# A perceiver block: GpSimd's band constants built behind the context rows, the context's power taken per pair, the feed-forward weights loaded with the last fill

### Which function is being tuned?

```python
def layer_norm(x, g, b):
    mu = jnp.mean(x, axis=-1, keepdims=True)
    var = jnp.mean((x - mu) ** 2, axis=-1, keepdims=True)
    return (x - mu) * jax.lax.rsqrt(var + EPS) * g + b
# cross attention: x is the context, latents the normalised block input
xn = layer_norm(x, g1, b1)
ln_lat = layer_norm(latents, g2, b2)
q = ln_lat @ Wq
kv = jnp.concatenate([xn, ln_lat], axis=1) @ Wkv
weight = jnp.einsum('bhld,bhnd->bhln', q * scale, k * scale)
weight = softmax(jnp.where(full_mask, weight, neg))
out = jnp.einsum('bhln,bhnd->bhld', weight, v)
...
# the whole
x = x + xattn(ctx_1024, _layernorm(x), mask, g1, b1, g2, b2, Wq, Wkv, Wout)
x = x + attn(_layernorm(x), Wq, bq, Wk, bk, Wv, bv, Wo, bo)   # |i - j| <= 16, 16 heads
x = x + ffn(_layernorm(x), router_weight, w1, w2)             # 8 experts, the best 2
```

### Which lines change?

Four things. (1) GpSimd builds the constants of the local attention's band, `identb` and `tri` behind the loop over the context rather than ahead of it; the scratch of the band lies in other columns of `reg`. (2) The power -0.5 of the context's variances is taken inside the loop over pairs, on the two columns of the pair, where it was one operation on all 16 columns per batch. (3) The load of the feed-forward weights no longer waits for the slabs of all batches, only for the last fill; the wait for the slabs stands ahead of the local attention's weights. (4) VectorE takes the moments of batch 3 two fills earlier.

```diff
@@ sync
-            sp.wait_ge(s["slab_free"], B + 2)
             sp.wait_ge(s["fill"], N_FILL)
             sp.dma_start(wide, w12).then_inc(s["w_in"], 16)
...
+            sp.wait_ge(s["slab_free"], B + 2)
             sp.dma_start(rw_s, rw).then_inc(s["late_in"], 16)
@@ gpsimd, ahead of the loop over batches
-            wide_band = zcflat[:, 0:160].bitcast(BF16)
-            link(pool.memset(wide_band, 0.0))
...
-            link(pool.affine_select(out=tri[:], in_=tri[:], compare_op=ALU.is_gt, fill=0.0, base=0,
-                                    pattern=[[1, E], [-1, E]], channel_multiplier=0))
             pool.wait_ge(s["mb_done"], 2)
@@ gpsimd, per batch
-                    pool.tensor_tensor(var, var, neghalf[:, 0:NC], ALU.pow).then_inc(s["ctx_rs"], 1)
-                    pool.wait_ge(s["ctx_rs"], 7 * b + 7)
-                    pool.sem_inc(s["passed_pool"], 1)
                     with pool.Fori(0, n) as i:
...
+                        two = rs[:].rearrange("p s (i c) -> p s i c", c=2)[:, par, bass.ds(i, 1), :].rearrange("p o c -> p (o c)")
+                        pool.tensor_tensor(two, two, neghalf[:, 0:2], ALU.pow).then_inc(s["z_full"], 1)
...
-                        pool.wait_ge(s["z_full"], 3 * u + 2)
+                        pool.wait_ge(s["z_full"], 4 * u + 3)
...
@@ gpsimd, behind the loop, ahead of the wait for the feed-forward weights
+            wide_band = reg[:, 5832:5912].bitcast(BF16)
+            link(pool.memset(wide_band, 0.0))
...
+            link(pool.affine_select(out=tri[:], in_=tri[:], compare_op=ALU.is_gt, fill=0.0, base=0,
+                                    pattern=[[1, E], [-1, E]], channel_multiplier=0))
@@ vector
-            after = {T_WQ: 0, T_LT - 1: 1, T_QQ + 5: 2, T_QQ + 12: 3}
+            after = {T_WQ: 0, T_LT - 1: 1, T_QQ + 5: 2, T_QQ + 10: 3}
```

More of the change, by code:

```diff
@@ L339, in _ @@
             pool.tensor_tensor(zl[:, :, 1, :], xn[:], zl[:, :, 0, :], ALU.subtract).then_inc(s["lat_ready"], 1)
-            wide_band = zcflat[:, 0:160].bitcast(BF16)
+            pool.wait_ge(s["mb_done"], 2)
+            number, before, pairs, pairs_before = counts(pool)
+            with pool.Fori(0, B // 2) as half:
+                for par in range(2):
+                    b = 2 * half + par
+                    n, off = pairs(b), pairs_before(b)
+                    even, odd = [[st[:, par, :, 3 * k + f] for f in range(3)] for k in range(2)]
+                    mean, diff, var = mv[:, par, :, 0], mv[:, par, :, 1], rs[:, par, :]
+                    pool.wait_ge(s["ctx_bn"], off + n)
+                    pool.sem_inc(s["passed_pool"], 1)
+                    pool.tensor_tensor(diff, even[1], odd[1], ALU.subtract).then_inc(s["ctx_rs"], 1)
+                    pool.tensor_tensor(mean, even[1], odd[1], ALU.add).then_inc(s["ctx_rs"], 1)
+                    pool.tensor_tensor(var, even[2], odd[2], ALU.add).then_inc(s["ctx_rs"], 1)
+                    pool.wait_ge(s["ctx_rs"], 6 * b + 3)
+                    pool.tensor_tensor(diff, diff, diff, ALU.mult).then_inc(s["ctx_rs"], 1)
+                    pool.tensor_scalar(var, var, 1.0 / D, EPS, ALU.mult, ALU.add)
+                    pool.wait_ge(s["ctx_rs"], 6 * b + 4)
+                    pool.sem_inc(s["passed_pool"], 1)
+                    pool.tensor_scalar(diff, diff, 0.25, None, ALU.mult).then_inc(s["ctx_rs"], 1)
+                    pool.tensor_scalar(mean, mean, 0.5, None, ALU.mult)
+                    pool.wait_ge(s["ctx_rs"], 6 * b + 5)
+                    pool.tensor_tensor(var, var, diff, ALU.add).then_inc(s["ctx_rs"], 1)
+                    pool.wait_ge(s["ctx_rs"], 6 * b + 6)
+                    pool.sem_inc(s["passed_pool"], 1)
+                    with pool.Fori(0, n) as i:
+                        rows = raw_pairs[:, par, bass.ds(i, 1), :, :].rearrange("p o c k -> p (o c) k")
+                        u = off + i
+                        hi, lo = [zc_pairs[:, bass.ds(u, 1), :, k, :].rearrange("p o c k -> p (o c) k") for k in range(2)]
+                        two = rs[:].rearrange("p s (i c) -> p s i c", c=2)[:, par, bass.ds(i, 1), :].rearrange("p o c -> p (o c)")
+                        pool.tensor_tensor(two, two, neghalf[:, 0:2], ALU.pow).then_inc(s["z_full"], 1)
+                        mean, scale = [v.rearrange("p s (i c) -> p s i c", c=2)[:, par, bass.ds(i, 1), :]
+                                       .rearrange("p o c -> p (o c)")[:, :, None].broadcast_to([128, 2, 127])
+                                       for v in (mv[:, :, :, 0], rs[:])]
+                        pool.tensor_tensor(rows[:, :, 0:127], rows[:, :, 0:127], mean, ALU.subtract
+                                           ).then_inc(s["z_full"], 1)
+                        pool.tensor_copy(rows[:, :, 127], last_row[:, bass.ds(NP * b + NP - 1 - i, 1), :]
+                                         .rearrange("p o c -> p (o c)")).then_inc(s["z_full"], 1)
+                        pool.wait_ge(s["z_full"], 4 * u + 3)
+                        pool.sem_inc(s["passed_pool"], 1)
+                        pool.tensor_tensor(rows[:, :, 0:127], rows[:, :, 0:127], scale, ALU.mult
+                                           ).then_inc(s["z_full"], 1)
+                        pool.wait_ge(s["z_full"], 4 * u + 4)
+                        pool.tensor_copy(hi, rows).then_inc(s["z_hi"], 1)
+                        pool.wait_ge(s["z_hi"], u + 1)
+                        pool.tensor_tensor(lo, rows, hi, ALU.subtract).then_inc(s["z_ready"], 1)
+                    pool.wait_ge(s["z_ready"], off + n)
+                    pool.sem_inc(s["slab_free"], 1)
```

### What does the profiler show before the change?

The page is one execution under the profiler, slowest core; times in us unless marked ns, Lnnn a source line. Parts: engine busy times, 40 slices in busy tenths (PEclk is TensorE's granted clock), DMA queues, the critical chain, the costliest instruction groups (busy, mean ns, idle before and its releaser), DMA issues.

```text
span 288.0 us, 6890 instructions
## 1 busy us (share of the span) xinstructions
PE 242.4 (84%) x2127; PEld 132.6 (46%) x2127; DVE 213.6 (74%) x369; ACT 129.9 (45%) x210; POOL 131.7 (46%) x207
## 2 busy tenths in 40 slices
PE   6879885867875899999999999999889775599994
PEld 3644332434342335457444634455357563343553
DVE  5788699997999966755773665647586886569984
ACT  2576855002020266554645545454444566325540
POOL 3758778760993154534435455354510400104541
PEclk9999999555555699999999999999999999559998
DMA  5600110017000011000000000000000000000000
GB/s 161 206 2 1 36 36 3 0 25 281 0 2 0 2 31 21 1 3 2 0 0 0 0 0 0 2 0 2 0 1 3 2 5 2 0 0 2 0 3 36
DMA packets 5705, 6.31 MB, mean 22 GB/s; under 512 B 1584, under 2 KB 4784, under 8 KB 5552
## 3 DMA queue, kind: packets, MB, share of 16 engines
q1 hardware_dynamic: 5536, 5.98, 6.6%
q10 hardware_dynamic: 144, 0.00, 0.0%
HBM read 5.65 MB, written 0.26 MB: 21 GB/s over the span
## 4 chain that ended last, share of the span: by engine, by line
PE 35%; DVE 28%; issue 15%; POOL 11%; ACT 4%; DMA 3%; DVEq 2%; POOLq 1%; SPq 1%; ACTq 0%
DVE reg L1404 5%; POOL reg L437 4%; DVE qq L1323 4%; PE ps L548 4%; PE ps L647 3%; PE ps L549 3%; PE ps L550 3%; PE ps L694 3%; DVE reg L1433 3%; PE ps L736 3%; PE ps L738 3%; PE ps L737 3%; DVE reg L1439 2%; PE ps L711 2%; DMA xs<-in_x 2%
## 5 line engine op out<-in xcount | busy, mean ns | idle before, releaser
L437 POOL CAST reg<-reg 128x512 f16<-128x512 f32 x64 | 50.9, 796 | 65.1 <-PE ps L738 53.2
L1433 DVE TENSOR_TENSOR reg<-reg 128x512 f16<-128x512 f32 x64 | 44.3, 701 | 34.5 <-POOL reg L437 34.5
L1071 ACT ACTIVATE reg<-ps,reg 128x512 f32<-128x512 f32 x48 | 31.6, 686 | 23.1 <-DVE reg L1433 17.4
L647 PE MATMUL ps<-zcT,qq 128*128 x96 | 24.1, 414 | 12.1 <-DVE reg L1404 7.0
L1404 DVE TENSOR_REDUCE reg<-ps 128x1024 f32 x24 | 28.2, 1218 | 2.8 <-PE ps L647 2.2
L1018 ACT ACTIVATE reg<-ps 128x512 f32<-128x512 f32 (+2 forms) x18 | 11.6, 665 | 40.7 <-PE ps L616 33.6
L1076 ACT ACTIVATE reg<-ps 128x1024 f16<-128x1024 f32 x16 | 16.4, 1024 | 17.6 <-PE ps L694 15.0
L1439 DVE SCALAR_TENSOR_TENSOR reg<-ps,reg 128x1024 f16<-128x1024 f32 x16 | 19.5, 1220 | 5.9 <-ACT reg L1076 5.9
L647 PEld LDWEIGHTS ps<-zcT,qq 128*128 128x128 f16 x96 | 10.9, 133 | 24.1 <-DVE reg L1404 13.2
L1018 ACT ACTIVATE qq<-ps 32x144 f32<-32x144 f32 (+7 forms) x38 | 15.2, 418 | 14.4 <-PE ps L786 3.7
L1031 ACT ACTIVATE qq<-ps,level 128x1024 f16<-128x1024 f32 x16 | 17.8, 1114 | 6.8 <-PE ps L550 6.8
(11 more groups left out here) (250 smaller groups left out, 547.2 us busy)
## 6 DMA issues: line engine op xcount, KB each, us to landing
reg<-in_L_ffn_w SPq DMA_DIRECT2D x1, 2112.0 KB, 8.2
raw<-in_ctx SPq DMA_DIRECT2D x6, 128.0 KB, 2.2
reg<-in_L_xattn_Wkv SPq DMA_DIRECT2D x2, 256.0 KB, 4.9
reg<-in_L_xattn_Wq SPq DMA_DIRECT2D x1, 512.0 KB, 6.1
reg<-in_L_xattn_Wkv SPq DMA_DIRECT2D x1, 512.0 KB, 7.0
wo_s<-in_L_xattn_Wout SPq DMA_DIRECT2D x1, 512.0 KB, 8.2
xs<-in_x SPq DMA_DIRECT2D x1, 256.0 KB, 5.1
qq<-reg SPq DMA_DIRECT2D x16, 4.0 KB, 1.8
```

The source lines that it names most:

```text
L437: pool.tensor_copy(ph[:, k, :], p32[:, k, :]).then_inc(s["p_hi"], 1)
L647: mm = pe.matmul(bank[:, m * 256:m * 256 + 256], query(4 * k + 2 * j + m, 0), keys, start=m == 0, stop=m == 1, skip_group_check=True)
L1071: act.activation(p32[:, k, :], ps[:, k, :], ACT.Exp, bias=bias, scale=XSCALE).then_inc(s["exp_done"], 1)
L1433: dve.tensor_tensor(pl[:, k, :], p32[:, k, :], ph[:, k, :], ALU.subtract).then_inc(s["p_ready"], 1)
```

### How fast was the old version?

| What | Number |
|---|---|
| time, median of 3 runs | 290.31 us (290.19 to 291.06) |
| the profiled execution, its own time | 290.07 us |
| its span | 288.0 us |
| VectorE busy, 15 to 36 us, 36 to 48 us | 16.35 of 21, 11.82 of 12 |
| VectorE busy, 48 to 64, 64 to 72, 72 to 88, 88 to 100 us | 15.11 of 16, 6.40 of 8, 15.28 of 16, 11.22 of 12 |
| GpSimd busy in the same four stretches | 12.37, 0.10, 15.46, 2.14 |
| TensorE's granted clock in them, and from 100 us on | 0.57, 0.50, 0.50, 0.58; 0.96 |
| feed-forward weights (2112 KB), from issue to landing | 8.2 us |
| context rows, per pair (128 KB) | 2.2 us |

### What did the forecast say?

Up to 100 us VectorE was taken to bound the kernel, GpSimd mattering only through slab release and holding up small VectorE operations. Terms -2.3 - 2.4 + 1.0 + 1.0 = -2.7 us; forecast 287.7 us, range 285.8 to 289.8.

### What happened to the run time?

The edit saved 1.4% of the run time.

The changed kernel takes 286.26 us (median of 6 executions, 285.00 to 287.27), the kernel before 290.25 us in the same comparison: a ratio of 0.986, 95% interval 0.9827 to 0.9892, which is 3.1 to 5.0 us less. The profiled executions stand closer together: 287.09 us after (span 285.0) against 290.07 us (span 288.0), 3.0 us less, at a mean granted clock of 0.888 and 0.889.

The account below looks back on a forecast made before the run.

Parts of the forecast that it names:

- The terms of the sum: Whole kernel: -2.3 - 2.4 + 1.0 + 1.0 = -2.7 us; the rest of GpSimd's gain off the path.
- The wait for the slab: VectorE's wait at 34.42 us for batch 2's rows, behind GpSimd's batch 0: the whole 2.28 us goes.
- Constants and power: GpSimd's work up to batch 0's release: 3.6 us and 2.1 us less, so batch 2's rows come 5.7 us earlier.
- Batch 2's shifts: VectorE's small operations at 84.58 us, held by GpSimd's conversions and `pick`: freed, about 2.4 us gained.
- Batch 0's shifts: VectorE's small operations at about 57 us would meet GpSimd's conversions: 1.0 us more.
- Batch 1's shifts: VectorE's small operations at about 66 us would meet GpSimd's conversions: 1.0 us more beyond 1.44 us of slack.
- The way to end slower: Shifts of batches 0 and 1 each held near 4 us, only 1.44 us slack: about 291.4 us; slower 0.06.

### Why was the prediction right in direction and range, and where its terms were off?

The kernel went from 290.25 to 286.26 us, 4.0 us less (3.1 to 5.0); 287.7 us had been forecast, in a range of 285.8 to 289.8. Two things made it faster. GpSimd released the slab of batch 0 early enough that VectorE no longer waited for the rows of batch 2 (2.28 us before, nothing after), and GpSimd's conversions moved off the softmax shifts of batch 2 (2.50 us), onto those of batch 1, where they cost less (1.69 us). Each of these small VectorE operations takes about 0.2 us by itself and up to 3.06 us while a long GpSimd operation runs; such a one is called held. From the profiled pair: -2.80 in the fills, -0.67 in the maxima, +0.47 behind them, -3.0 us in all. What lies behind the maxima took 189.99 to 190.86 us in the eight kernels that were traced, so 0.47 us there is within what varies. (The terms of the sum, -2.7 us, give 287.6 us from 290.31, not 287.7.)

- **The wait for the slab goes, 2.3 us: as forecast.** VectorE's first reduction starts 2.80 us earlier. How much the new order gains depends on when the fills begin. The three kernels with the old order of GpSimd's work began the reduction at 48.84, 48.43 and 48.56 us although the last run of fills in front of the wait began at 24.44, 25.17 and 25.50 us: a late start is swallowed by the wait. In the five with earlier context work the reduction follows the start of that run after 21.29 us (21.86 in one), so a late start is passed on (46.04 to 46.77 us). The means are 48.61 and 46.43 us, 2.2 us apart; from equal starts at 24.4 us it would be 3.1 us, 0.8 us more than the wait, mainly because the moments of batches 2 and 3 lost gaps of their own. VectorE's moments of batch 3 were taken two fills earlier in all five; that part was not tested alone.
- **Which part removes it: either.** Constants and power were added up as 5.7 us; batch 0 came 7.4 us earlier (29.90 to 22.49 us), since idle time in front of its first operation (2.12 to 0.90 us) and behind the power (0.45 us to nothing) went as well, all of it for only 2.3 us of wait. With the constants put back in front of the context VectorE still did not wait, and with the power taken per batch again neither. Past the end of the wait, a faster GpSimd bought nothing in the fills beyond the gaps named above.
- **Batch 2's shifts are freed, 2.4 us: as forecast.** 2.50 us in the trace. That the shifts are on the path was tested in the kernel before: with only the fill of `pick` moved ahead of the conversions, the long tensor_scalar fell from 3.06 to 1.32 us, the maxima by 1.80 us and the time by 0.1 to 1.8 us (290.55 to 289.03 us).
- **Batch 0's shifts cost 1.0 us more: wrong, 0.11 us.** The conversions were put at 57 us, which was right (57.16), and the chain "about 57 us"; it ran from 56.00 to 57.97 us, and of the conversions only the first met it, at its last operation (0.81 us for 0.19). The other half of the miss is that this chain was no free one in the kernel before, as the forecast took it to be: GpSimd's last work on the context held it (1.89 us from first to last, 1.97 after the change, 1.1 undisturbed). With the conversions held back, the stretch over batch 0's shifts took 11.15 us, against 11.74 before and 11.85 after. One hold took the place of another. With the constants in front of the context again, the conversions started at 54.93 us and this stretch took 13.55 us, 1.70 more than in the changed kernel; the next one, over batch 1's shifts, was 0.86 us shorter. That kernel took 288.90 us, 2.6 us over the changed one. The trace accounts for 0.9 us of it by the holds; the rest is open. So the constants, with the cheaper power in place, are worth something behind the context by keeping GpSimd's long operations away from batch 0's shifts, where the forecast counted them for the slab alone.
- **Batch 1's shifts cost 1.0 us beyond the slack: too small, 1.69 us.** Four of its six operations were held, 4.3 us from first to last for 1.1 us undisturbed. With the conversions held back until this chain was through, batch 2's reductions followed 2.0 us sooner; that kernel took 284.96 us, with an interval that overlaps the changed kernel's.
- **The two errors cancelled, by luck:** 2.0 us had been set against the gain there, 1.8 us came.
- **The way to end slower** was priced at 291.4 us. Its own figures (two chains held for 4 us each, 1.44 us of slack once, against gains of 4.7 us) come to about 292 us. Neither chain was held that long: batch 1's lost 3.2 us and batch 0's 0.9 us against an undisturbed one.
- **The weights' earlier load.** In the kernel before, alone, it gave 1.2 us (288.92 us), since conversions that start at 63.5 us and not at 71.9 us are through before batch 2's shifts. In the changed kernel, undone, the median was 287.24 us, 1.0 us higher with overlapping intervals, the span 285.2 us for 285.0, and batch 2's shifts stayed free: GpSimd is early enough without it. The parts overlap and their gains can't be added.

What stays open is about 1 us between the medians (4.0 us) and the profiled pair (3.0 us). Executions of one and the same kernel differ by more than that, and the fast ones have the higher granted clock of TensorE: of the changed kernel, those at a mean of 0.910 and 0.916 took 285.24 and 285.00 us, those at 0.888 and 0.892 took 287.09 and 287.27 us. That the change itself favours the one or the other was not shown.

The Trainium skill, page "SBUF — State Buffer", section "Who interferes with whom", says that VectorE and GpSimd share a pair of SBUF ports, that a tensor_scalar in a two-port mode meets any GpSimd operation there and a VectorE operation with two SBUF inputs only one that reads SBUF, and that a tensor_reduce does not meet GpSimd at all. The traces agree, as far as they show it: the 128x32 tensor_scalar took 0.18 us alone and 1.20 us under GpSimd's memset (which mode it ran in, no trace shows), the tensor_tensor of 128x16 two operations ahead of it took 0.14 us under that same memset but 0.63 us under a GpSimd cast in the changed kernel, and the tensor_reduce of 128x128 took 0.36 us under a conversion and without one. By that rule the small shift operations are exposed and the large reductions from PSUM (1.2 us each in every trace) are not, which fits that the place of GpSimd's work relative to these small operations is what moved the maxima.

### What carries over to other kernels?

When an engine off the critical path is made faster, ask first how long the wait is that it ends (here 2.3 us, for a release that came 7.4 us earlier), and then where its long operations land next. Look for what it runs over already, too: a chain that is held before the change has less to lose. A chain of six VectorE operations of 0.2 us each lost 3 to 4 us here to GpSimd operations of 0.8 to 1.8 us that run back to back. Look for the odd long one among equals (3.06 us beside 0.18 us), and try holding GpSimd's work until the chain is through: one added wait made the maxima 2.65 us shorter in the trace, and the median 1.3 us lower, which is not clear of the noise.

### What did the runs show of the hardware?

- A held tensor_scalar can lose more than one GpSimd operation. In the kernel before it started at 84.58 us, during a conversion (84.30 to 85.85 us), and ended at 87.64 us with the memset that followed without a wait:

```profile
85.80 1.80 POOL L420 MEMSET reg<- 128x2048 f16 x1
```

  In the changed kernel, where a cast followed the conversion, it got through in between (67.53 to 68.85 us, the conversion ending at 68.80 us). Why the memset held it on and the cast did not is open.
- The power -0.5 on GpSimd: 0.55 us for 128x1, 0.72 us for 128x2, 0.87 us for 128x3, 1.02 us for 128x4 and 2.93 us for 128x16. That fits about 0.4 us and 0.16 us more for each column. Six powers on two columns (4.3 us) replaced four on sixteen (11.7 us) here.
- The wait that a trace shows depends on when the waiting engine arrives. The one for the slab read 2.28, 1.12 and 0.73 us in executions of three kernels with the old order of GpSimd's work, while the end of the fills moved by only 0.4 us.
